# Attention with its weights normalised on ScalarE and its query tiles in another order, and other chains around the experts

### Which function is being tuned?

```python
scores = jnp.einsum('bhtd,bhsd->bhts', q, k) / jnp.sqrt(jnp.float32(HD))
scores = jnp.where(causal[None, None], scores, jnp.float32(-1e+30))
att = jax.nn.softmax(scores, axis=-1)
y = jnp.einsum('bhts,bhsd->bhtd', att, v).transpose(0, 2, 1, 3).reshape(Bx, Tx, Cx)
x = x + y @ wo.T
flat = _rmsnorm(x, ln2_w).reshape(-1, Cx)
probs = jax.nn.softmax(flat @ router_w.T, axis=-1)
tp, ti = jax.lax.top_k(probs, TOPK)
...
# layer 1: xn is the normalised row, once more normalised
logits = jnp.einsum('bsd,de->bse', xn, Wr) + br
top_vals, top_idx = jax.lax.top_k(logits, K)
w = jax.nn.softmax(top_vals, axis=-1)
```

### What was edited?

- The sums of the weights come from the exponential itself (accum_out); VectorE inverts one column for each head, and ScalarE scales the weights by it before they are transposed. The block of ones beside the values is gone, and ScalarE copies the output of a step.
- The steps go through the query tiles in the order 4, 0, 4, 0, 3, 1, 3, 1, 2, 2, and TensorE makes the scores two heads ahead.
- A tile's output projection, its sum with XN and its sum of squares follow inside the steps.
- The layer norm and RMS norm ahead of the attention take both powers in one GpSimd operation; the two layer norms in a row of layer 1 become one with another epsilon.
- Layer 1's router logits come out in the row layout directly, with the bias from a broadcast row. Routing has one comparison fewer, and the mix of the chosen weights is worked out at the end of the chain.
- Exp's table is loaded by an activation of one element ahead of the routers of layers 1 to 3; in layer 3 all five tiles of the hidden rows are transposed before the slots, and the load for the ninth block of experts waits for the second block's gathered rows; the first block of layer 0's experts takes the second block's rows one wait earlier.

```diff
 HID3 = M3 * 128
+STEPS = [(t, g, j) for t, g in ((4, 0), (0, 0), (4, 1), (0, 1), (3, 0), (1, 0), (3, 1), (1, 1), (2, 0), (2, 1)) for j in range(2)]
...
+                wo = wv(w0, W0, "wo", KD)
+                pairs = len(STEPS) // 2
+
+                def scores(s):
+                    t, g, j = STEPS[s]
                     keys = (t + 1) * TP
-                    if m:
-                        pe.wait_ge(probs_ready, 2 * (m - 1) + j + 1)
+                    if s >= 2:
+                        pe.wait_ge(probs_ready, s - 1)
                     for c0, c1 in ((0, min(keys, 512)), (512, keys)):
                         if c1 > c0:
                             mm = pe.matmul(PF[0:TP, j * 1024 + c0:j * 1024 + c1],
@@ -549,48 +554,51 @@
                                            qkT[64 * g:64 * g + 64, 2, c0:c1], start=True, stop=True)
                     mm.then_inc(scores_full, 1)
 
-                def turn(m, j):
-                    t, g = steps[m]
-                    pe.wait_ge(probs_ready, 2 * m + j + 1)
-                    if m:
-                        pe.wait_ge(pt_copied, 2 * (m - 1) + j + 1)
+                def turn(s):
+                    t, g, j = STEPS[s]
+                    pe.wait_ge(scaled_ready, s + 1)
+                    if s >= 2:
+                        pe.wait_ge(pt_copied, s - 1)
                     for kb in range(t + 1):
                         bank, at = (4 + j, kb * 128) if kb < 4 else (7, j * 128)
                         if kb == 4:
-                            pe.wait_ge(pt_copied, 2 * m + j)
+                            pe.wait_ge(pt_copied, s)
                         mm = pe.transpose(PS[0:TP, bank, at:at + TP], probs[:, j, kb * TP:(kb + 1) * TP],
                                           ident[0:TP, 0:TP])
                     mm.then_inc(pt_full, 1)
 
                 def output(m):
-                    t, g = steps[m]
+                    t, g, j = STEPS[2 * m]
                     pe.wait_ge(pt_copied, 2 * m + 2)
                     if m:
                         pe.wait_ge(y_taken, m)
                     for kb in range(t + 1):
-                        mm = pe.matmul(PS[:, 6, 0:2 * TP], vv_flat[:, kb, 64 * g:64 * g + 128],
+                        mm = pe.matmul(PS[0:64, 6, 0:2 * TP], vv[:, kb, 64 * g:64 * g + 64],
                                        pT[m % 2][:, kb, :], start=(kb == 0), stop=(kb == t))
                     mm.then_inc(y_out_full, 1)
 
-                scores(0, 0)
-                scores(0, 1)
-                for m in range(len(steps) + 1):
-                    for j in range(2):
-                        if m < len(steps):
-                            turn(m, j)
-                        if m + 1 < len(steps):
-                            scores(m + 1, j)
-                        if m and j == 0:
-                            output(m - 1)
-
-                wo = wv(w0, W0, "wo", KD)
-                for t, c0, c in tiles(N):
-                    bank = dve_bank()
-                    pe.wait_ge(y_taken, len(steps) if bank == 6 else 2 * (t + 1))
+                def project(m):
+                    t, k_ = STEPS[2 * m][0], LAST.index(m)
+                    pe.wait_ge(y_taken, m + 1)
+                    if k_:
+                        pe.wait_ge(proj_taken, k_)
                     for k in range(KD):
-                        mm = pe.matmul(PS[0:c, bank, 0:D], XT[:, k, c0:c0 + c], wo[:, k, :],
+                        mm = pe.matmul(PS[0:TP, 7, 0:D], XT[:, k, t * TP:(t + 1) * TP], wo[:, k, :],
                                        start=(k == 0), stop=(k == KD - 1))
-                    mm.then_inc(dve_full, 1)
+                    mm.then_inc(proj_full, 1)
+
+                scores(0)
+                scores(1)
+                for s in range(len(STEPS) + 2):
+                    if s + 2 < len(STEPS):
+                        scores(s + 2)
+                    if s < len(STEPS):
+                        turn(s)
+                    if s % 2 == 0 and 2 <= s <= 2 * pairs:
+                        output(s // 2 - 1)
+                    if s % 2 and (s - 3) // 2 in LAST:
+                        project((s - 3) // 2)
+                pe.wait_ge(proj_taken, NT)
...
@@ -751,7 +759,7 @@
             def layer1_moe():
                 transposes(ROOT)
                 emptied()
-                logits_turned(XT, wv(wr, WR, "l1", KD), KD)
+                logits(XT, wv(wr, WR, "l1", KD), KD)
...
 
-                for t in range(3):
+                for t in range(NT):
                     turn_hidden(t)
                 places(3)
-                for t in range(3, NT):
-                    turn_hidden(t)
                 slot_table(3)
                 emptied()
 
...
+
+                mv = col[:, 64:64 + NT * 2].rearrange("p (t s) -> p t s", t=NT)
+                for t in range(NT):
+                    ins = dve.bn_aggr(mv[:, t, :], stats[:, t, :])
+                link(ins)
+                dve.tensor_scalar(col[:, 0:NT], mv[:, :, 1], 1.0, 1e-5, ALU.mult, ALU.add)
+                rstd(dve.tensor_scalar(col[:, 104:104 + NT], mv[:, :, 1], 1.0 + 1e-6, 1e-11, ALU.mult, ALU.add))
+                for t in range(NT):
+                    dve.tensor_scalar(ROOT[:, t, :], X[:, t, :], mv[:, t, 0:1], col[:, 112 + t:113 + t],
+                                      ALU.subtract, ALU.mult).then_inc(xn_ready, 1)
+                for t in range(NT):
+                    ins = dve.tensor_scalar(XN[:, t, :], X[:, t, :], mv[:, t, 0:1], col[:, 8 + t:9 + t],
+                                            ALU.subtract, ALU.mult)
...
@@ -1269,7 +1281,12 @@
                     return v.unsqueeze(2).broadcast_to([TP, NT, NX])
 
                 b = bank()
-                taken(dve.tensor_copy(lg, PS[0:TP, b, 0:NT * NX].rearrange("p (t e) -> p t e", t=NT)))
+                logit = PS[0:TP, b, 0:NT * NX].rearrange("p (t e) -> p t e", t=NT)
+                if L == 1:
+                    dve.wait_ge(router_in, 16)
+                    taken(dve.tensor_tensor(lg, logit, l1_br.unsqueeze(1).broadcast_to([TP, NT, NX]), ALU.add))
+                else:
...
-                link(dve.tensor_tensor(gate64[:, 1], gate64[:, 1], before8, ALU.mult))
-                link(dve.tensor_tensor(gate64[:, 0], gate64[:, 0], gate64[:, 1], ALU.add))
+                link(dve.tensor_tensor(greater, other, own, ALU.subtract))
+                link(dve.scalar_tensor_tensor(gate64[:, 1], gate64[:, 0], 0.0, before8, ALU.is_ge, ALU.mult))
+                link(dve.scalar_tensor_tensor(gate64[:, 0], gate64[:, 0], 0.0, gate64[:, 1], ALU.is_gt, ALU.max))
                 link(dve.tensor_reduce(rank, greater, AX.X, ALU.add))
                 dve.tensor_scalar(chosen[:, 0:NT, :], rank, K - 0.5, None, ALU.is_lt).then_inc(chosen_ready, 1)
 
                 link(dve.tensor_tensor(hot_, rank.unsqueeze(2).broadcast_to([TP, NT, K, NX]),
                                        iota[:, 0:K].unsqueeze(1).unsqueeze(3).broadcast_to([TP, NT, K, NX]),
                                        ALU.is_equal))
-                if L == 1:
-                    dve.wait_ge(exp_ready, L + 1)
-                link(dve.tensor_tensor(picked_[:, 0], hot_, weight.unsqueeze(2).broadcast_to([TP, NT, K, NX]), ALU.mult))
...
-                    t, g = steps[m]
+                rsum = col[:, 164:166]
+                rinv = col[:, 166:168]
+
+                def row_max(s):
+                    t, g, j = STEPS[s]
                     keys = (t + 1) * TP
-                    dve.wait_ge(scores_full, 2 * m + j + 1)
+                    dve.wait_ge(scores_full, s + 1)
                     score = PF[0:TP, j * 1024:j * 1024 + keys]
                     link(dve.tensor_tensor_reduce(score, score, ahead_mask[:, N - keys:N], 1.0, -3.0e38, ALU.add, ALU.max,
                                                   mx[:, j:j + 1]))
-                    if m:
-                        dve.wait_ge(probs_ready, 2 * (m - 1) + j + 1)
+                    if s >= 2:
+                        dve.wait_ge(probs_ready, s - 1)
                     dve.tensor_scalar(nmx[:, j:j + 1], mx[:, j:j + 1], -0.125, None, ALU.mult).then_inc(nmax_ready, 1)
...
 
-                def take_turned(m, j):
-                    t, g = steps[m]
-                    dve.wait_ge(pt_full, 2 * m + j + 1)
+                def invert(s):
+                    j = s % 2
+                    dve.wait_ge(probs_ready, s + 1)
+                    dve.reciprocal(rinv[:, j:j + 1], rsum[:, j:j + 1]).then_inc(inv_ready, 1)
+
+                def take_turned(s):
+                    t, g, j = STEPS[s]
+                    m, near = s // 2, min(t + 1, 4)
+                    dve.wait_ge(pt_full, s + 1)
                     if m >= 2:
                         dve.wait_ge(y_out_full, m - 1)
-                    near = min(t + 1, 4)
                     ins = dve.tensor_copy(pT[m % 2][:, 0:near, j * TP:(j + 1) * TP], turned(4 + j)[:, 0:near, :])
                     if t == 4:
```

(176 more changed lines are left out.)

28 lines of the change are left out of this document (5 added, 23 removed).

### Where does the old version spend its time?

One profiled execution on the slowest core, in us unless ns is written; L12 is line 12 of the kernel. 1 busy time (PEld: TensorE's weight loads), 2 busy tenths in 40 slices (PEclk: granted clock), 3 DMA queues, 4 the chain that ended last, 5 costly groups with the idle time before them and its releaser, 6 DMA issues.

```text
span 1173.7 us, 13363 instructions
## 1 busy us (share of the span) xinstructions
PE 934.8 (80%) x4608; PEld 711.9 (61%) x4608; DVE 518.3 (44%) x1566; ACT 249.0 (21%) x505; POOL 121.2 (10%) x124
## 2 busy tenths in 40 slices
PE   2899689649999498378967978799796979679496
PEld 2888345549999365168844444587684644355485
DVE  4667677542222321622368887432335051330322
ACT  0000011102222114122245554133101111013210
POOL 1000000012221200034300000000101000000141
PEclk9899857769999799669966888799897996699798
DMA  9000000128887502138330000044100000220672
GB/s 324 38 0 1 0 1 1 44 71 308 316 317 263 197 1 107 44 113 302 105 109 1 1 0 1 1 161 170 73 1 1 0 1 1 107 77 32 215 249 80
DMA packets 24606, 112.41 MB, mean 96 GB/s; under 512 B 3944, under 2 KB 7822, under 8 KB 17381
## 3 DMA queue, kind: packets, MB, share of 16 engines
q1 hardware_dynamic: 18981, 94.90, 22.8%
q0 software_dynamic: 5568, 16.78, 4.1%
HBM read 99.88 MB, written 11.79 MB: 95 GB/s over the span
## 4 chain that ended last, share of the span: by engine, by line
PE 70%; DVE 16%; DMA 5%; issue 4%; ACT 3%; POOL 1%; DVEq 1%; SPq 0%; POOLq 0%; ACTq 0%
PE PS L653 7%; PE PS L496 5%; PE PS L387 5%; PE PS L847 4%; PE PS L400 4%; PE PS L668 4%; PE PS L710 4%; PE PS L1030 4%; PE PS L696 3%; PE PS L458 3%; PE PS L833 2%; PE PS L767 2%; PE PS L379 2%; DMA arena<-flat_rows,route 2%; PE PS L778 2%
## 5 line engine op out<-in xcount | busy, mean ns | idle before, releaser
L653 PE MATMUL PS<-HT,ring 128*128 128x128 f32 x680 | 80.3, 278 | 2.5 <-DVE HT L1235 2.5
L653 PEld LDWEIGHTS PS<-HT,ring 128*128 128x128 f32 x680 | 79.9, 195 | 3.9 <-issue 3.1
L2167 POOL TENSOR_TENSOR col<-col,power 125x5 f32<-125x5 f32 x12 | 14.2, 1180 | 628.6 <-DVE col L1111 518.1
L2198 POOL DMA_INDIRECT slot_rows<-ST,route x46 | 46.5, 1011 | 175.7 <-ACT ST L1981 101.7
L496 PE MATMUL PS<-HT 125*125 125x250 bf16 x480 | 59.0, 290 | 3.6 <-DVE HT L1462 3.6
L1580 DVE TENSOR_TENSOR HT<-HT,PS 128x256 f32<-128x256 f32 (+1 forms) x51 | 19.2, 376 | 96.1 <-ACT HT L1970 77.7
L496 PEld LDWEIGHTS PS<-HT 125*125 125x125 bf16 x480 | 57.8, 149 | 4.7 <-DVE HT L1462 4.7
L833 PE MATMUL PS<-const,HT 125*125 125x125 f32 x200 | 40.6, 345 | 20.2 <-ACT HT L2078 19.9
L847 PE MATMUL PS<-arena,HT 125*33 125x375 f32 (+1 forms) x160 | 55.5, 489 | 0.0
L833 PEld LDWEIGHTS PS<-const,HT 125*125 125x125 f32 x200 | 31.7, 234 | 34.8 <-ACT HT L2078 30.2
L668 PE MATMUL PS<-ring,HT 128*128 128x256 f32 x204 | 46.7, 379 | 0.0
(11 more groups left out here) (398 smaller groups left out, 1784.2 us busy)
## 6 DMA issues: line engine op xcount, KB each, us to landing
ring<-in_experts SPq DMA_DIRECT2D x17, 1386.0 KB, 6.3
ring<-in_experts SPq DMA_DIRECT2D x17, 768.0 KB, 6.2
ring<-in_experts SPq DMA_DIRECT2D x11, 1026.0 KB, 8.0
arena<-in_experts SPq DMA_DIRECT2D x6, 1026.0 KB, 8.3
ring<-in_experts SPq DMA_DIRECT2D x6, 1024.0 KB, 5.7
arena<-in_experts SPq DMA_DIRECT2D x6, 1024.0 KB, 7.0
arena<-in_gnn SPq DMA_DIRECT2D x5, 1024.0 KB, 5.8
ring<-in_experts SPq DMA_DIRECT2D x8, 513.0 KB, 3.6
```

The source lines that it names most:

```text
L653: mm = pe.matmul(PS[:, bank, at:at + SLOTS], both[:, j, k, m * 128:(m + 1) * 128], xs[0][i % 2][:, k, :], start=(k == 0), stop=(k == KD - 1))
```

### How fast was the old version?

| | us |
|---|---|
| median of 3 runs (lowest, highest) | 1175.84 (1173.4, 1176.8) |
| the profiled execution, its own time | 1175.51 |
| its span | 1173.7 |
| granted TensorE clock, mean of the span | 0.858 of full speed |

### Faster or slower?

The edit saved 1.5% of the run time.

The changed kernel takes 1159.82 us (median of 4 runs, 1157.7 to 1161.0) against 1176.32 us (4 runs, 1173.4 to 1183.1); the ratio is 0.985 with a 95% interval of 0.9804 to 0.9895. The time went down, as forecast, and by more than the runs spread, but by 16.5 us where 35 were forecast, and it lies outside the range of 1129 to 1157 us.

What follows compares the result with a forecast made beforehand. In the attention, TensorE and VectorE were held to share the limit, leaving TensorE's own work. Gains of 17 + 5.7 + 2 + 2 + 2 + 1 + 6 + 1, about 36 us, less 1, gave 1141 us, between 1129 and 1157 us.

Steps and rivals of the forecast that it cites:

- the other chains: Short serial chains outside the attention's steps, claimed to count in full; some 20 us together.
- The forecast sum of the attention: First scores to the projection's square sums, 71.8 us: claimed to fall to 55 us, giving back about 17 us.
- for new waits: Whole kernel: 1 us taken off the summed gain for waits that the change adds.
- The inversions on VectorE: Attention's ten steps: ten inversions of 1.72 us taken off, 17.2 us of VectorE; less than all removed comes back.
- some microseconds: Attention: low-clock time which, with waits at both ends, brings TensorE's work from about 48 to 55 us.
- The route by which the forecast had the kernel end slower: Attention's denser steps never get the high clock: about 96 us, 24 more than now; kernel 1180 us; slower, chance 0.02.
- One norm in place of two in layer 1: Layer 1: the write of ROOT starts at 474.74 instead of 480.43 us, 5.7 us gained.
- The joined powers: Ahead of the attention: 2 us gained, since the writes of XN still delay the transposed copies.
- Layer 1's logits and routing: Layer 1's logits made in the row layout give 2 us; fewer steps in three routings give 2 us.
- The second block's earlier rows: Second block: its rows come earlier, 1 us gained.
- Layer 3's gather: Layer 3: first gather starts 4.5 us earlier, with the last hidden row's tile turned earlier and the table load moved.
- the held-back load: Layer 3: the held-back expert load clears the first gather's way for another 1.5 us.

### Why was the prediction right in its direction and wrong in its size?

**The main cause.** The new steps put a serial link, the exponential, the read of its sum, the inversion on VectorE and the scaling on ScalarE, between the scores of a head and its transposes, and TensorE, which works in its program's order, stood and waited for it: seven times and 7.7 us in the changed kernel's profile. With the scaling still made but written to a spare tile, so that nothing waits for it, the kernel took 1148.2 us in place of 1159.8, and the stretch from the first scores to the power of the next norm 55.7 us in place of 68.5. Leaving inversion and scaling out altogether gave the same, 1146.6 and 55.6 us. Of what the forecast had too much, the attention makes 14.7 us (17 forecast, 2.3 measured) and the other chains about 5.

**The forecast sum of the attention, 17 us off its 72, down to 55.** This term failed. The attention's new steps are worth 3.5 us between the two profiles, and 2.3 us by putting the old steps back into the changed kernel (1162.1 against 1159.8 us). What failed in it is the claim that only TensorE's own work is left on the path, with waits "at both ends" and 1 us taken off "for new waits". The new link stands in every one of 20 heads, and it cost 13.0 us of the stretch. The rest of the term was sound: against the old steps in the changed kernel, the new ones without the link take 55.6 in place of 70.9 us and the whole 1146.6 in place of 1162.1, so without the link the new steps were worth 15 of the 17 us. The estimate of TensorE's own work was good: the 55.6 us, forecast as 55, are 53.1 busy us at a mean clock of 0.86 and 2.5 idle ones, for a forecast of 48 us at the high clock, some microseconds at the low clock and some waits. To find the link ahead of a run, one follows one head through all engines in their program order: ScalarE makes the exponential of the next head ahead of the scaling of this one, and TensorE has only one head's scores in between. Whether the scaling put ahead of the next exponential would have hidden the link, no run shows.

**Long and short tiles in turn.** The forecast gave the order no weight. It makes the link visible: behind a long tile's exponential TensorE has the scores of a short tile, 0.5 to 0.8 us, against 2.5 us of a long one at the low clock. With the tiles in falling order and nothing else changed, the kernel took 1150.6 us and the stretch 60.9 us, with 3.0 us of waits for the scaling in place of 7.7.

**The inversions on VectorE, 17 us of them.** The forecast said that not all of what is removed would come back, and yet gave 17 us. With the inversions left out of the kernel before, it took 1166.9 in place of 1176.9 us, 10 us, and they came unevenly. The first 30 us of the stretch did not move (clock 0.51, TensorE busy for 29.3 of 30 us); the rest fell from 42.1 to 32.0 us, by 4.1 us of TensorE's idle time and 6.0 of its busy time: from 191 to 211 us the granted clock was 1.00 where it had been 0.75 and 0.91.

**TensorE's clock.** The forecast allowed "some microseconds" at the low clock. In both kernels it stayed near 1.2 GHz for the first 30 us (0.51 before, 0.56 after), and the waits cost more by it: of the 13.0 us that the link costs, 7.9 are idle time and 5.1 are the same matmuls at a lower clock. The Trainium skill, in "TensorE: Matmul & The Clock Gate", section "Part 1: The HAM clock gate (the "warmup" mystery)", says that the throttled state is the default and that activity releases it. The trace bears that out in part: with the gaps gone, the clock of these 30 us rose from 0.56 to 0.74, and with matmuls of constants ahead of the steps TensorE entered them at 2.4 GHz and lost it at the first waits, for 1.6 us of gain in the stretch. But the kernel before had TensorE busy for 29.2 of 30 us and was granted 0.51 all the same; why is open. The route by which the forecast had the kernel end slower, all steps at the low clock, did not come: in the changed kernel the clock was 1.00 behind the first 40 us.

**The other chains, 20 us forecast.** They gave 14.7 us (the changed kernel with the old steps, 1162.1, against 1176.9 us); the pieces read below from the two profiles, with layer 3's, make 13.3 of them. (The forecast's terms add up to 36.7 us, 17 and 19.7, where it wrote about 36.) One norm in place of two in layer 1 gave just what was forecast: 7.6 us from the aggregation of its statistics to the first write of the normalised rows (ROOT) became 1.9, 5.7 us. The joined powers gave 1.6 us of 2, read from the last statistics to the first scores: the first matmul of the projections behind them came 2.1 us earlier, and these matmuls took 11.2 us where they took 10.4; from 138 to 151 us the mean clock was 0.89 where it was 1.00. Layer 1's logits and routing gave 2.5 us, layer 0's routing 0.9. The second block's earlier rows showed no gain that can be told: its start came 9.2 us behind the first block's where it was 8.6, since more of the first block ran at 1.2 GHz (its first 40 matmuls took 7.2 us where they took 6.2).

**Layer 3's gather, 4.5 us forecast, and 1.5 for the held-back load.** The wait, for the last hidden row's store, was rightly named, but its new limit was missed. From the first router matmul to the first gather it is 23.7 us in place of 26.3, 2.6 us. The gather still waits for that store, and the stores now queue up at their issue, 7.9 us for ten; the last row had been copied at 1075.8 us, 4.1 us before the issue of the last store ended:

```profile
1071.88 4.39 SPq L2410 DMA_DIRECT2D flat_rows<-w  x6
...
1076.31 1.64 SPq L2410 DMA_DIRECT2D flat_rows<-XWE  x2
1077.99 1.86 SPq L2410 DMA_DIRECT2D flat_rows<-MB  x2
...
1078.92 3.95 DMA flat_rows<-MB
```

The table of rows to gather was ready at 1081.0 us, 2.7 us ahead of the gather. The load that now waits for the gathers cleared nothing there: the first expert matmul follows the first gather by 9.6 us in both kernels. This reading is from the two profiles alone; no run took it apart.

**The clock elsewhere.** Between the two profiles stretches that the change does not touch moved by up to 4 us either way with the granted clock: the end of layer 1's graph layer by 3.6 us later, its experts by 3.9 us earlier. The kernel before without the inversions showed the same slow end of the graph layer, so this is not the change. Likewise the norm ahead of the attention, behind a graph layer that no run changed, began between 124.98 and 127.05 us in the eight profiles, with the granted clock of 65 to 95 us in two patterns (about 1.00 and 0.9, or 0.89 and 0.77) that both occur with and without the changed steps.

### What carries over to other kernels?

When work moves off a busy engine, ask what it now stands between. Here 20 small operations cost no engine's capacity and yet 12 us, because they lay between a matmul's result and the next instruction of TensorE's own program. Count the work that TensorE has in that gap: an order that puts a short piece behind a long one leaves the long one's latency bare, and a wait may be paid twice, once as idle time and once through the clock (here 7.9 and 5.1 us).

### What was not expected of the hardware?

- TensorE was granted 0.51 of its clock over 30 us in which it was busy for 29.2 us (the steps of the kernel before); in the changed kernel without the new link, with its tiles in another order and busy for 29.98 us, it was granted 0.74.
- A transfer of 4-byte pieces held up the queue behind it. The router's bias row is broadcast to 128 partitions as 1,024 pieces, and the next transfer's issue took 10.60 us where it took 0.33. Nothing is seen to have waited for what lay behind it: VectorE's wait for the input rows was 9.2 us before and 9.5 after, and TensorE was busy for 10.4 of the 15 us from 20 us on in both.

```profile
10.37 0.39 SPq L2296 DMA_DIRECT2D route<-in_cols  x1
10.81 10.60 SPq L2298 DMA_DIRECT2D poolw<-in_poolw  x1
```

- The sum that the exponential gives out is an instruction of its own, 0.19 us for each head on ScalarE.
